# Output-weight tiles asked for one attention step ahead, each laid out as one run per partition

**Profile.** One profiled execution on the slowest core, in us unless ns is written; L12 is line 12 of the kernel. 1 busy time (PEld: TensorE's weight loads), 2 busy tenths in 40 slices (PEclk: granted clock), 3 DMA queues, 4 the chain that ended last, 5 costly groups with the idle time before them and its releaser, 6 DMA issues.

```text
span 1997.4 us, 26350 instructions
## 1 busy us (share of the span) xinstructions
PE 1801.8 (90%) x8904; PEld 1631.9 (82%) x8904; DVE 1130.4 (57%) x2116; ACT 730.9 (37%) x1500; POOL 775.0 (39%) x556
## 2 busy tenths in 40 slices
PE   7999999999999999999999997787858696859598
PEld 6999999998888888899998887676858586859586
DVE  7610655664333333666666896566657575747564
ACT  4212110123333232211112475555556464646534
POOL 3224422252222220222223475455555464545434
PEclk9999999999999999999999998897979797979899
DMA  4122432356333342332323697776858586868553
GB/s 135 56 69 95 131 102 86 102 174 190 114 114 114 121 132 81 100 131 97 102 98 110 204 281 200 186 206 168 216 155 220 155 225 158 227 164 227 151 139 102
DMA packets 183840, 291.52 MB, mean 146 GB/s; under 512 B 47824, under 2 KB 146384, under 8 KB 182720
## 3 DMA queue, kind: packets, MB, share of 16 engines
q1 hardware_dynamic: 183744, 290.32, 50.4%
HBM read 193.01 MB, written 97.26 MB: 145 GB/s over the span
## 4 chain that ended last, share of the span: by engine, by line
PE 63%; DMA 10%; POOL 8%; ACT 3%; SPq 2%; DVE 2%; issue 1%; DVEq 0%; ACTq 0%; POOLq 0%
PE bank L200 60%; DMA e_raw_wo<-in_wo 10%; POOL e_p_t_low L1920 3%; POOL e_q_low L1650 2%; SPq L1622 1%; POOL e_k_low L1654 1%; PE bank L106 1%; POOL e_wo_third_low L1929 1%; POOL e_wo_second_low L1929 1%; PE bank L2292 1%; SPq L1627 1%; PE bank L186 1%; POOL e_wo_first_low L1929 1%; PE bank L2305 1%; DMA aw_weights_then_ctx_rows<-in_wk 0%
## 5 line engine op out<-in xcount | busy, mean ns | idle before, releaser
L200 PE MATMUL bank<-shared_operand_high,w_first_high 128*128 128x448 f32 (+1 forms) x768 | 279.8, 364 | 1.9 <-DVE shared_operand_low L558 1.2
L200 PE MATMUL bank<-shared_operand_low,w_first_high 128*128 128x448 f32 (+1 forms) x768 | 279.1, 363 | 0.0
L200 PE MATMUL bank<-shared_operand_high,w_first_low 128*128 128x448 f32 (+1 forms) x768 | 279.1, 363 | 0.0
L200 PE MATMUL bank<-e_p_t_high,e_v_high 128*128 128x448 f32 x192 | 86.3, 450 | 127.3 <-DVE e_p_t_low L1977 127.3
L324 POOL TENSOR_TENSOR shared_operand_low<-ctx_raw,shared_operand_high 128x768 fp32r<-128x768 f32 x64 | 119.5, 1879 | 196.5 <-ACT shared_operand_high L320 196.5
L1693 ACT ACTIVATE e_scores<-e_scores,e_least 128x375 f32<-128x375 f32 x256 | 153.6, 601 | 72.4 <-DVE e_least L1685 72.4
L1444 POOL TENSOR_TENSOR w_first_low<-aw_weights_then_ctx_rows,w_first_high 128x1024 fp32r<-128x1024 f32 x30 | 72.4, 2414 | 221.3 <-ACT w_first_high L1416 221.3
L200 PEld LDWEIGHTS bank<-e_p_t_high,e_v_high 128*128 128x128 f32 x192 | 43.9, 229 | 139.1 <-issue 135.3
L200 PEld LDWEIGHTS bank<-shared_operand_high,w_first_high 128*128 128x128 f32 x768 | 145.0, 189 | 13.1 <-POOL w_first_low L496 1.4
L200 PEld LDWEIGHTS bank<-shared_operand_high,w_first_low 128*128 128x128 f32 x768 | 145.0, 189 | 11.4
L200 PEld LDWEIGHTS bank<-shared_operand_low,w_first_high 128*128 128x128 f32 x768 | 145.1, 189 | 11.1
(11 more groups left out here) (259 smaller groups left out, 4802.4 us busy)
## 6 DMA issues: line engine op xcount, KB each, us to landing
probabilities<-q_rotated_then_x_rows SPq DMA_DIRECT2D x64, 768.0 KB, 4.2
ctx_raw<-in_ctx_t SPq DMA_DIRECT2D x64, 384.0 KB, 4.0
e_shuffled_then_xn_t<-probabilities SPq DMA_DIRECT2D x128, 192.0 KB, 4.9
e_shuffled<-probabilities SPq DMA_DIRECT2D x128, 192.0 KB, 4.9
e_raw_wo<-in_wo SPq DMA_DIRECT2D x32, 512.0 KB, 6.7
aw_weights_then_ctx_rows<-in_wq SPq DMA_DIRECT2D x30, 512.0 KB, 3.7
q_rotated<-q_rotated_then_x_rows SPq DMA_DIRECT2D x64, 224.0 KB, 1.9
e_raw_then_a<-q_rotated SPq DMA_DIRECT2D x64, 224.0 KB, 4.7
```

The lines of the kernel that those rows point to most:

```text
L200: mm = pe.matmul(out, stationary[a], moving[b], start=(first and i == 0), stop=(last and i == 2))
```

**Timings so far.**

| what | value |
|---|---|
| time, median of 3 runs | 2005.52 us (2002.15 to 2011.22) |
| profiled execution, its time | 1999.18 us |
| its span in the profile | 1997.4 us |
| PE busy | 1801.8 us (90%) |
| DVE busy | 1130.4 us (57%) |
| ACT busy | 730.9 us (37%) |
| POOL busy | 775.0 us (39%) |
| chain that ended last, share of e_raw_wo<-in_wo | 10% |
| DMA e_raw_wo<-in_wo, 32 of 512 KB | 6.7 us from issue to landing, median |

**Computes.**

```python
q = (query @ wq).reshape(bs, sq, HQ, DK).transpose(0, 2, 1, 3)
k = (key @ wk).reshape(bs, sk, HKV, DK)
v = (value @ wv).reshape(bs, sk, HKV, DV)
...
q = apply_rope(q, pos)
k = apply_rope(k, curr_seq_pos + jnp.arange(sk))
scores = jnp.einsum('bhqd,bhkd->bhqk', q, k) / scale
...
attn = jax.nn.softmax(scores + m[:, None, :, :], axis=-1)
out = jnp.einsum('bhqk,bhkd->bhqd', attn, v)
out = out.transpose(0, 2, 1, 3).reshape(bs, sq, HQ * DV)
return out @ wo
```

**Patch.** The request for tile u of the output weights moves from step u of SyncE's list to the step before (for tile 0 of a group, the last step of the group before), and within a step it moves behind the loads of the probabilities; in the first group only the place within the step changes. In DRAM the weights are laid out by tile, so that the 4 x 256 values of a tile and partition are one run of 4 KB, where they were four runs of 1 KB. The buffers, the splits and all the arithmetic are the same.

```diff
@@ -1848,7 +1848,7 @@
                 sp.wait_ge(last_heads.w_low, last_heads.units // 2 + b + 3)
             else:
                 sp.wait_ge(wo_low, 4 * g + b - 1)
-            sp.dma_start(raw_wo[:, b % 2], k.wo1[g, :, :, b * 256:(b + 1) * 256]).then_inc(wo_in[b % 2], 16)
+            sp.dma_start(raw_wo[:, b % 2], k.wo1[g, b]).then_inc(wo_in[b % 2], 16)
 
         def step(s, u, g):
             if s == STEPS - BATCH - 6:
@@ -1860,18 +1860,20 @@
                 first.load_qk(sp, s + 6, (u + 6) % 8, g + (u + 6) // 8)
             if s + 2 < STEPS:
                 first.load_v(sp, s + 2, (u + 2) % 8, g + (u + 2) // 8)
+            if 1 <= s <= FILLED:
+                last_heads.store(sp, s - 1)
+            if s + 2 < STEPS:
+                first.carry_in(sp, s + 2)
             if g == 0 and u == 1:
                 load_wo(0, 0)
             if g == 0 and u == 2:
                 load_wo(1, 0)
             if g == 0 and u in (4, 5):
                 load_wo(u - 2, 0)
-            if g > 0 and u < 4:
-                load_wo(u, g)
-            if 1 <= s <= FILLED:
-                last_heads.store(sp, s - 1)
-            if s + 2 < STEPS:
-                first.carry_in(sp, s + 2)
+            if g > 0 and u < 3:
+                load_wo(u + 1, g)
+            if g + 1 < GROUPS and u == BATCH - 1:
+                load_wo(0, g + 1)
 
         steps(sp, step)
 
@@ -2386,7 +2388,7 @@
 
         return rows(np.broadcast_to(np.arange(experts, 0, -1, dtype=np.float32), (SEQ, experts)))
 
-    wo = np.asarray(L1_xattn_wo).reshape(GROUPS, PER_GROUP, P, DIM).transpose(0, 2, 1, 3)
+    wo = np.asarray(L1_xattn_wo).reshape(GROUPS, PER_GROUP, P, 4, 256).transpose(0, 3, 2, 1, 4)
```

**Outcome.** Faster: a run takes 10.4% less time than it did.

| | before | after |
|---|---|---|
| time, median of 4 runs each | 2008.37 us (2002.15 to 2014.31) | 1801.08 us (1797.51 to 1802.12) |
| ratio to the kernel before | | 0.8965, 95% interval 0.8932 to 0.8998 |
| its span in the profile | 1997.4 us | 1795.7 us |
| mean granted TensorE clock | 0.95 | 0.994 |

A forecast was written before the change was run, and what follows sets the result against it. Waits for output-weight tiles were taken to bound four of eight attention steps in later groups. Groups of 74 us instead of 103.3 save 205 us, for 1800; 10.8 us steps give 1829; with some congestion between, 1808 us, range 1780 to 1840.

The forecast's parts named there:

- ScalarE's wait for a tile that SyncE asked for in the step of its split: First four of eight attention steps, from the second head group on: 216.4 us in 29 waits, nearly all removable.
- The sum per group: Eight attention steps: four at 8.75 and four at about 9.7 us give 74 us instead of 103.3; seven groups save 205.
- The step about the landing time: Output-weight tiles in attention: 4 KB runs should land towards 4 to 5 us, not 6.7, giving steps of 8.8 to 9.3.
- The other term: SyncE's tile request in attention: behind the four loads of the probabilities, 11.7 us after the step's start.
- The bound from the DMA engines: Attention steps with a tile: 0.52 MB more at 260 GB/s adds 2.0 us, giving 10.8 us steps and 1829 us total.
- The case put forward as the strongest way to end slower: Attention: full DMA engines delay tiles a whole step, other four steps stretch to 9.8 us, 2035 us; slower given 0.01.
- The clock: TensorE in attention: granted clock, 0.91 in the stalled step and 1.00 in full ones, should help a little.

**Why the prediction was right, and which step of it was off.**

The prediction was 1808 us with a range of 1780 to 1840; 1801 us were measured.

**The cause was named rightly: ScalarE's wait for a tile that SyncE asked for in the step of its split.** ScalarE works in order, so it stood still until the tile had landed, and the others stood behind it: TensorE's idle time in the attention fell from 171.6 to 28.2 us. In one such step of the kernel before, the tile was asked 9.2 us after the step's start, landed 7.95 us later and was split in 1.06 us, which makes its 18.1 us. With the requests moved as in the change and the weights in their old layout the kernel took 1798 us against 1999 us for the kernel before on the same chip, a ratio of 0.8993, where the whole change gives 0.8965 and the intervals overlap. With the long runs alone it took 1994.9 us, 0.3% less. With the long runs and the requests one step ahead, but at their old place in front of the loads of the probabilities, it took 1777.5 us, a ratio of 0.8900: the gain comes from the step ahead, and not from the place behind those loads. In the traces the wait of ScalarE for tiles fell from 216.4 to 23.1 us, and a step with a tile from 16.7 to 9.8 us; 28 such steps make 192 us of the 202 by which the two traced executions differ.

**The sum per group held.** Forecast were 74 us per group of eight steps instead of 103.3, times seven, or 205 us. Measured were 73.9 us on average in the groups 1 to 6, where the kernel before took 103.8. The last group went from 93.4 to 69.1 us, so it saved 24 us where 29 had been counted; together the seven saved 204 us.

**The step about the landing time failed, and its sum came out by two errors that cancelled.** The prediction expected runs of 4 KB to land sooner than runs of 1 KB, in 4 to 5 us, and steps of 8.8 to 9.3 us by that. They landed after 5.6 us, while runs of 1 KB asked at the same place landed after 5.4 us; asked at the old place, 4 KB runs took 6.6 us and 1 KB runs 6.7. The landing time went with the place of the request, not with the length of the run: with 4 KB runs, still one step ahead, but asked in front of the loads of the probabilities, it was 7.3 us. The Trainium skill's page "DMA: Bandwidth & Descriptors", section "Specifications", puts the least transfer for line rate at 512 B, above which lie both runs of this case; the measured pair of 5.6 and 5.4 us agrees with that. In its sum the prediction kept the old landing time of 6.7 us, and there the 5.6 us measured were less. The other term was wrong in the other direction: the request was put 11.7 us after the start of a step, read from a step of the old kernel without tiles, and went out after 12.9 us on average (11.3 to 14.8). So (12.9 + 5.6 + 1.06) / 2 is 9.8 us, next to the 9.7 forecast from 11.7 and 6.7. Either error alone would have moved the sum by some 15 us; that they cancelled was luck.

**The bound from the DMA engines was not the one that held.** The prediction had a second case, in which the bytes of a tile lengthen each step to 10.8 us, since a step without tiles already showed the engines busy for all of its time. With the request moved in front of the loads of the probabilities the groups went from 73.9 to 70.6 us, and the kernel took 1777.5 us or 0.8900 of the kernel before, with the same bytes, at 279 GB/s. So what still lengthened the steps in the changed kernel was the late place of the request in SyncE's list, and not the traffic. The price came out near in its total, though: with four more loads of 512 KB in each group, so that every step carried one, the kernel took 1846.9 us, and a group grew by 1.9 us per load, where 2.0 us had been worked out. But the steps in which the loads went out mostly kept 8.4 to 8.8 us. The stores of the probabilities behind them landed later, SyncE lost its lead, and the next group's first step took 15.2 to 16.4 us. Whether a lack of room in the DMA engines or the place behind the added loads held the stores up stays open. The case put forward as the strongest way to end slower, tiles that come a whole step late, did not occur: they landed 5.6 us after their request.

**The clock rose, as forecast, but was no help on top of the sum.** The prediction named the rise of the granted clock as a further small help. Before, in the step with the 18.1 us, TensorE came back from a wait at the low one of its two levels, 1.2 GHz: the granted clock was 0.51 from 1541.73 to 1544.81 us, and 1.00 in the 5.2 us behind that. The timeline of the kernel before (busy times of matmuls overlap, so starts are to be compared):

```profile
1541.73 0.71 PE L200 MATMUL bank<-e_p_t_high,e_v_high 128*128 128x448 f32 x1 [5.16 <-DVE e_p_t_low L1977]
1542.24 0.57 PE L200 MATMUL bank<-e_p_t_low,e_v_high 128*128 128x448 f32 x1
1542.61 0.58 PE L200 MATMUL bank<-e_p_t_high,e_v_low 128*128 128x448 f32 x1
1542.98 0.58 PE L200 MATMUL bank<-e_p_t_high,e_v_high 128*128 128x448 f32 x1
```

And the same products in the kernel after, behind a shorter wait, with a granted clock of 1.00 from 1541.39 to 1543.31 us:

```profile
1541.39 0.44 PE L200 MATMUL bank<-e_p_t_high,e_v_high 128*128 128x448 f32 x1 [1.71 <-DVE e_p_t_low L1979]
1541.67 0.36 PE L200 MATMUL bank<-e_p_t_low,e_v_high 128*128 128x448 f32 x1
1541.87 0.37 PE L200 MATMUL bank<-e_p_t_high,e_v_low 128*128 128x448 f32 x1
1542.08 0.37 PE L200 MATMUL bank<-e_p_t_high,e_v_high 128*128 128x448 f32 x1
```

A start every 0.37 us before is one every 0.20 us after, once the first product is through. The granted clock over the attention rose from 0.88 to 0.99, and TensorE's busy time in it fell from 624 to 572 us. These 53 us are no gain on top of the 205 us forecast: the steps of 8.75 us in the sum had TensorE at full clock, and those of 9.7 us were worked out from requests and landings, so they are inside it. The Trainium skill, "TensorE: Matmul & The Clock Gate", section "What's actually happening", says that the throttled clock is the default and that activity releases the throttle, and lists the two states 1.2 and 2.4 GHz. The rows agree: after the 5.16 us of idleness the low level, after 1.71 us the high one.

**What to carry to other kernels.**

An engine that works in order and splits, copies or casts what it has just been sent for pays for the whole way of that transfer: look for a wait that repeats with the same DMA's name, and ask for the data one step earlier if its buffer is free by then. Then look at where the request stands in the issuing queue: behind requests that themselves wait for something (here the store of the probabilities) it inherits their wait, and here the place in front of them was worth 13 to 21 us more than the place behind them. A longer contiguous run was worth 0.3% at most where the short one was 1 KB already.

**What the runs showed of the hardware that was not expected.**

- A mean busy share of 1.00 of the DMA engines was not their limit. The same engines showed 1.00 at 260 GB/s in a step without tiles and 1.02 at 279 GB/s in a group of the fastest kernel.
- The landing time of the same 512 KB went from 5.4 to 7.3 us with the place of its request among others, and did not follow the run length (1 KB or 4 KB).
- A load whose data nobody waits for still cost 1.9 us, once every step had one. The chain of waits led through the stores asked right behind such loads, which took 7.3 to 7.7 us instead of 4.9.
